# Gated linear attention and a factored feed-forward layer on eight cores: the first tile's layer norms staggered with ScalarE's copies, most loads begun past the branch, weight copies stored on arrival

### What is the reference?

```python
def reference(x, W_qkv, conv_w, W_z, W_b, W_a, dt_bias, A_log, W_out, G...):   # x: 4 x 4096 x 1024
    h = layernorm(x)
    mixed = silu(causal_conv4(h @ W_qkv.T, conv_w))          # 3072 channels, 4 taps, per channel
    q, k, v = split(mixed)                                   # 16 heads of 64
    z, beta = h @ W_z.T, sigmoid(h @ W_b.T)
    g = -exp(A_log) * softplus(h @ W_a.T + dt_bias)
    q, k = l2norm(q) * 64 ** -0.5, l2norm(k)
    # per token: S = S * exp(g) + outer(k, v * beta);  o = q @ S
    x = x + (rmsnorm(o) * silu(z)) @ W_out.T
    h = layernorm(x)                                         # real half | imaginary half
    return x + complex_matmul(h, unfold(G...)) + bias
```

### What was edited?

The order of the first tile's start is rewritten. `boot` begins two loads, x's first 128 rows and the identity, ahead of the branch; the other nine are issued in the branch. The copy of the transposed tokens out of PSUM goes from DVE to ACT, in a function of its own, and the four groups' statistics, norms and copies are called in a staggered order. The store of weight block i+2 is issued beside the projection of block i (it was that of block i itself), and the store of a diagonal block is issued when it is built (it was after its convolution). POOL's first four further weight loads wait for the third group of x (it was the fourth).

```diff
--- before.py
+++ after.py
@@ -263,16 +263,8 @@
         begun.add(name)
 
     def boot():
-        for m in range(4):
-            begin(nc.sync, f"qxa{m}", x2[m - 2] if m in (2, 3) else xa[m],
-                  d_x[m * 128:(m + 1) * 128, :])
-        begin(nc.gpsimd, "qwc0", wr[0], d_w[8])
-        begin(nc.gpsimd, "qc0", wab.rearrange("p a b -> p (a b)"), d_wab)
+        begin(nc.sync, "qxa0", xa[0], d_x[0:128, :])
         begin(nc.gpsimd, "qc5", i128b, d_i128)
-        begin(nc.sync, "qc1", i128f, d_i128)
-        begin(nc.sync, "qc2", cw.rearrange("p a b -> p (a b)"), d_cw)
-        begin(nc.sync, "qc3", prow[:, 0:2], d_prow)
-        begin(nc.gpsimd, "qc4", bones32.rearrange("p a b -> p (a b)"), d_bones32)
 
     def emit(NPRE, NOWN):
         NT = NPRE + NOWN
@@ -318,9 +310,18 @@
             Y.need(norm_tok.get(m - 4 if m in (4, 5) else m - 2))
             xa_tok[m] = q_xa[m if m in (2, 3) else m % 2].go(Y, xbuf(m), xrow(m))
 
-        for m in range(4):
-            xa_tok[m] = q_xa[m].tok
-        t_wab, t_i128f, t_cw, t_prow, t_bones32, t_i128b = (q_c[i].tok for i in range(6))
+
+        xa_tok[0] = q_xa[0].tok
+        t_i128b = q_c[5].tok
+        t_wab = q_c[0].go(G, wab.rearrange("p a b -> p (a b)"), d_wab)
+        w0_tok = q_wc[0].go(G, wr[0], d_w[8])
+        xa_tok[1] = q_xa[1].go(Y, xa[1], xrow(1))
+        t_i128f = q_c[1].go(Y, i128f, d_i128)
+        t_cw = q_c[2].go(Y, cw.rearrange("p a b -> p (a b)"), d_cw)
+        xa_tok[2] = q_xa[2].go(Y, xbuf(2), xrow(2))
+        t_prow = q_c[3].go(Y, prow[:, 0:2], d_prow)
+        xa_tok[3] = q_xa[3].go(Y, xbuf(3), xrow(3))
+        t_bones32 = q_c[4].go(G, bones32.rearrange("p a b -> p (a b)"), d_bones32)
         t_sel = cload(Y, sel, d_sel)
         t_mask32 = cload(Y, mask32, d_mask32)
 
@@ -365,8 +366,10 @@
                 wscr_tok[cc] = None
 
         def w_keep(i):
+            if i not in w_tok:
+                return
             u, cc = w_uses[i]
-            if wscr_tok.get(cc) is None:
+            if wscr_tok[cc] is None:
                 Y.need(w_tok[i])
                 wscr_tok[cc] = q_ws[i % NW].go(Y, wscr[cc], wr[i % NW])
 
@@ -385,11 +388,6 @@
                     out=dr[sl].rearrange("p (a b) -> p a b", a=4),
                     in0=i128f[:, None, :].broadcast_to([128, 4, 128]),
                     in1=cw[:, cc, :, None].broadcast_to([128, 4, 128]), op=ALU.mult))
-                dscr_tok[cc] = None
-
-        def d_keep(i):
-            u, cc = d_uses[i]
-            if dscr_tok.get(cc) is None:
                 Y.need(d_tok[i])
                 dscr_tok[cc] = q_ds[i % ND].go(Y, dscr[cc], dr[i % ND])
 
@@ -419,6 +417,15 @@
         def ln1_rstd(m):
             if m < 4 * NT:
                 rs_tok[m] = rstd(bnA[m % 2], st_tok[m])
+
+        first_ps = {}
+
+        def ln1_first(m):
+            k, pb = first_ps[m]
+            S.need(tr_tok[m])
+            tr_tok[m] = ring_free[k] = S.mark(S.e.copy(
+                out=lnxT[0][:, :, m * 128:(m + 1) * 128],
+                in_=pb.rearrange("p (a b) -> p a b", a=8)))
 
         def ln1_norm(m):
             if m >= 4 * NT:
@@ -437,10 +444,8 @@
                     ins = P.e.transpose(out=pb[:, dc * 128:(dc + 1) * 128],
                                         in_=lnx[m % 2][:, dc * 128:(dc + 1) * 128],
                                         identity=i128b)
-                V.need(P.mark(ins))
-                tr_tok[m] = ring_free[k] = V.mark(V.e.tensor_copy(
-                    out=lnxT[0][:, :, m * 128:(m + 1) * 128],
-                    in_=pb.rearrange("p (a b) -> p a b", a=8)))
+                tr_tok[m] = P.mark(ins)
+                first_ps[m] = (k, pb)
                 x_load(m + 4 if m < 2 else m + 2)
                 return
             Y.need(norm_tok[m], stream_done.get(u - 2))
@@ -516,7 +521,7 @@
                                                                    in_=ps[:, 1:4]))
             i, k, ps, t = proj_mm(u, cc)
             proj_tok[(u, cc)] = t
-            w_keep(i)
+            w_keep(i + 2)
             w_issue(i + NW)
             old = pre_user[j]
             pre_user[j] = (u, cc)
@@ -548,7 +553,6 @@
                 ins = P.e.matmul(ps, dr[i % ND][:, tap * 128:(tap + 1) * 128],
                                  pre[:, j, tap:tap + 512], start=(tap == 0), stop=(tap == 3))
             t = conv_tok[(u, cc)] = P.mark(ins)
-            d_keep(i)
             d_issue(i + ND)
             S.need(t, *att_done.get(u - 2, ()))
             silu_tok[(u, cc)] = ring_free[k] = S.mark(S.e.activation(
@@ -1027,13 +1031,15 @@
                     unfolding[0] = None
 
 
-        w_tok[0] = q_wc[0].tok
+        w_tok[0] = w0_tok
         wscr_tok[w_uses[0][1]] = None
-        G.need(xa_tok[3])
+        G.need(xa_tok[2])
         for i in range(1, NW):
             w_issue(i)
         t_bones = cload(G, bones.rearrange("p a b -> p (a b)"), d_bones)
         t_bonesq = cload(G, bonesq.rearrange("p a b -> p (a b)"), d_bonesq)
+        w_keep(0)
+        w_keep(1)
         late = {}
         ffnw = [None]
 
@@ -1041,11 +1047,18 @@
         ln1_rstd(0)
         ln1_stats(1)
         ln1_rstd(1)
-        for m in range(4):
-            ln1_norm(m)
-            if m < 2:
-                ln1_stats(m + 2)
-                ln1_rstd(m + 2)
+        ln1_norm(0)
+        ln1_stats(2)
+        ln1_rstd(2)
+        ln1_norm(1)
+        ln1_first(0)
+        ln1_stats(3)
+        ln1_rstd(3)
+        ln1_norm(2)
+        ln1_first(1)
+        ln1_norm(3)
+        ln1_first(2)
+        ln1_first(3)
         for i in range(ND):
             d_issue(i)
         ln1_stats(4)
```

### What did one profiled run look like?

One profiled execution on the slowest core, in us unless ns is written; L12 is line 12 of the kernel. 1 busy time (PEld: TensorE's weight loads), 2 busy tenths in 40 slices (PEclk: granted clock), 3 DMA queues, 4 the chain that ended last, 5 costly groups with the idle time before them and its releaser, 6 DMA issues.

```text
span 899.8 us, 14152 instructions; the slowest of 8 cores (864.7 to 899.8 us)
## 1 busy us (share of the span) xinstructions
PE 656.8 (73%) x4616; PEld 293.5 (33%) x4616; DVE 414.7 (46%) x681; ACT 338.2 (38%) x587; POOL 195.4 (22%) x231
## 2 busy tenths in 40 slices
PE   0675469999991089998853999869999997644563
PEld 0322134434440044443421444324444443322221
DVE  3533336666660146435410445783555662534432
ACT  0253335575661046454410465332544443111100
POOL 2020000000010000002121230541422551745310
PEclk9987889999996589999975999988999999666777
DMA  6699459989999999978789765866856757444321
GB/s 149 151 203 192 145 127 281 233 225 229 219 224 81 62 199 224 224 203 145 171 205 136 220 159 152 187 177 134 207 140 165 203 138 123 72 106 107 83 82 35
DMA packets 177247, 146.62 MB, mean 163 GB/s; under 512 B 119574, under 2 KB 140268, under 8 KB 177040
## 3 DMA queue, kind: packets, MB, share of 16 engines
q1 hardware_dynamic: 166416, 123.51, 59.1%
q0 software_dynamic: 10752, 22.13, 15.0%
HBM read 111.39 MB, written 18.56 MB: 144 GB/s over the span
## 4 chain that ended last, share of the span: by engine, by line
PE 43%; DMA 23%; DVE 9%; issue 9%; ACT 7%; SPq 7%; POOL 1%; DVEq 0%; ACTq 0%; POOLq 0%
PE pRG L501 22%; DMA dscr<-s_d 6%; PE pRG L548 6%; DMA s_lnxT<-s_lnx 5%; DMA wscr<-s_w 5%; SPq L131 4%; PE pRG L932 3%; PE pA L974 3%; SPq L136 3%; PE pB L932 3%; ACT s_post L554 2%; ACT L554 1%; DMA s_rb<-rscr 1%; DMA s_ktil<-s_post 1%; PE pRG L974 1%
## 5 line engine op out<-in xcount | busy, mean ns | idle before, releaser
L501 PE MATMUL pRG<-s_lnxT,s_w 128*128 128x512 bf16 x1408 | 340.0, 397 | 48.6 <-DMA s_w<-wcat 22.0
L501 PEld LDWEIGHTS pRG<-s_lnxT,s_w 128*128 128x128 bf16 x1408 | 136.8, 101 | 223.8 <-issue 80.6
L548 PE MATMUL pRG<-s_pre,s_d 128*128 128x512 bf16 x608 | 147.8, 382 | 8.6 <-ACT s_post L554 6.8
L554 ACT ACTIVATE s_post<-pRG 128x512 bf16<-128x512 f32 x152 | 86.0, 592 | 32.7 <-PE pRG L548 32.3
L857 POOL TENSOR_TENSOR s_S<-s_S,s_gam 128x512 f32<-128x512 f32 x32 | 33.4, 1045 | 262.5 <-DVE s_S L885 248.3
L525 ACT CAST s_pre<-pRG 128x512 bf16<-128x512 f32 x70 | 41.0, 586 | 121.5 <-PE pRG L501 120.7
L528 DVE CAST s_pre<-pRG 128x512 bf16<-128x512 f32 x82 | 56.3, 689 | 65.4 <-PE pRG L501 65.1
L412 ACT ACT_TABLE_LOAD x32 | 41.1, 1283 | 116.1 <-DVE s_pre L478 91.6
L548 PEld LDWEIGHTS pRG<-s_pre,s_d 128*128 128x128 bf16 x608 | 55.4, 98 | 81.4 <-issue 21.3
L746 DVE TENSOR_TENSOR s_ktil<-s_ktil,s_ekT 128x1024 bf16<-128x1024 bf16 x30 | 46.1, 1536 | 51.0 <-DMA s_ktil<-s_post 51.0
L554 ACT ACT_TABLE_LOAD x32 | 41.1, 1283 | 32.2 <-PE pRG L548 32.1
(11 more groups left out here) (157 smaller groups left out, 745.2 us busy)
## 6 DMA issues: line engine op xcount, KB each, us to landing
s_w<-wscr SPq DMA_DIRECT2D x144, 256.0 KB, 3.6
s_d<-dscr SPq DMA_DIRECT2D x128, 128.0 KB, 4.1
s_xa<-x SPq DMA_DIRECT2D x30, 512.0 KB, 5.2
s_w<-wcat POOLq DMA_DIRECT2D x32, 256.0 KB, 6.1
wscr<-s_w SPq DMA_DIRECT2D x32, 256.0 KB, 5.8
s_x<-x SPq DMA_DIRECT2D x14, 512.0 KB, 6.3
s_rb<-rscr POOLq DMA_DIRECT2D x24, 256.0 KB, 5.4
y<-s_x SPq DMA_DIRECT2D x12, 512.0 KB, 3.0
```

The lines of the kernel that those rows point to most:

```text
L501: ins = P.e.matmul(ps, w[:, dc * 128:(dc + 1) * 128], lnxT[u % 2][:, dc, :], start=(dc == 0), stop=(dc == 7))
L548: ins = P.e.matmul(ps, dr[i % ND][:, tap * 128:(tap + 1) * 128], pre[:, j, tap:tap + 512], start=(tap == 0), stop=(tap == 3))
L554: silu_tok[(u, cc)] = ring_free[k] = S.mark(S.e.activation(out=post[u % 2][:, :, cc * 128:cc * 128 + 128], in_=ps.rearrange("p (a b) -> p ...
```

### How fast was the old version?

| what | value |
|---|---|
| median of 3 runs | 902.59 us |
| lowest, highest | 896.23, 908.62 us |
| the profiled execution | 901.92 us, span on its slowest core 899.8 us |
| spans of cores 0 to 7 | 899.8, 899.3, 884.0, 867.7, 883.2, 864.7, 896.7, 899.8 us |
| granted TensorE clock, cores 0 to 7 | 0.895, 0.882, 0.899, 0.905, 0.893, 0.907, 0.889, 0.882 |
| busy on the profile's page | PE 73%, DVE 46%, ACT 38%, POOL 22% |
| chain that ended last | PE 43%, DMA 23%, DVE 9%, issue 9%, ACT 7%, SP's queue 7% |
| of it by line | PE L501 22%, `dscr<-s_d` 6%, `s_lnxT<-s_lnx` 5%, `wscr<-s_w` 5% |

### What happened to the run time?

Run time went down by 4.7%.

| what | before | after |
|---|---|---|
| median of 4 runs | 903.17 us | 864.11 us |
| lowest, highest | 896.23, 908.62 us | 861.07, 903.72 us |
| the profiled execution, its span | 901.92, 899.8 us | 864.25, 862.7 us |
| spans of the even cores 0, 2, 4, 6 | 899.8, 884.0, 883.2, 896.7 us | 862.7, 852.5, 860.0, 850.7 us |
| spans of the odd cores 1, 3, 5, 7 | 899.3, 867.7, 864.7, 899.8 us | 824.4, 828.1, 827.5, 829.3 us |

The ratio is 0.9532, with a 95% interval of 0.9469 to 0.9595: the change made the kernel 4.7% faster.

The account below looks back on a forecast made before the run. The prediction took a queue, with waits for stores to land, to bound the first tile. Gains of 21 us there and 4 us at the start, 25 together, took 902.6 to about 877 us, range 854 to 893.

Parts of the forecast that it names:

- The bottleneck: First tile: loads and builds wait for stores to land; core 7's DVE waits 29.1 us, POOL 29.3 us, overlapping.
- landings would come to lie under matmuls: First tile: diagonal stores start six blocks sooner, weight stores two, so most landings fall under matmuls that run anyway.
- The sum for an odd core: Slowest odd core, 29 to 120 us: 33.5 us PE idle and some 7 us slow clock; 25 us gain including the start.
- 21 from the first tile: First tile of the slowest odd core: about half of 41 us comes back; diagonal building, evictions and transposes stay.
- 4 from the start: Start: four transposes lie 11 us apart; ACT copying and DVE going straight to the next statistics take 4 us off.
- The even cores have more to win, so they should not set the end afterwards: Even cores' projections wait 36.8 us for first weight loads, part of it behind large loads at that tile's end.
- The way to the other side: SP waits for a load just issued, holding transposes and scratch loads; about 896 us, within 2% (chance of within 2%: 0.29).

### Why was the prediction right, and where it was wrong?

**The main cause is the diagonal store issued when its block is built.** With that alone the kernel took 877.4 us against 909.5, 3.5% less (ratio 0.9655, interval 0.9536 to 0.9774), where the whole change brought 4.7% and 4.9% on two chips. Before, the store was issued behind the convolution, and the next build in its slot waited for it to land: 21.0 us of DVE's time on cores 0 and 2 and 29.1 on core 7, of which 3.0, 1.4 and nothing are left with that store alone. The first tile of cores 2 and 4 fell from 140.7 and 142.7 us to 125.9 and 125.1, and to 122.3 and 124.9 with the whole change. These are the cores to read it from, because their 2 MB load of the output weights landed in 22 us before, and in 22 and 23 with that store alone. Core 0's larger fall, from 155.1 to 126.3 us, also holds that load, which took 38.1 us there before and 22.2 then. So 15 to 18 of the 31 us of the diagonal store are shown as its own; why the load landed sooner beside it on cores 0 and 6 was not found.

**The bottleneck was named rightly.** The prediction said that a queue and not an engine bounds the first tile, and that landings would come to lie under matmuls. PE's idle time on core 7 from 29 to 120 us fell from 33.5 to 18.1 us, and the granted clock of the two later stretches rose from 0.79 and 0.78 to 0.94 and 0.89. On the odd cores, which the prediction reckoned with, it takes both stores, as it said: their first tile took 81 to 85 us before, 76 to 81 with the diagonal stores moved alone, 80 to 82 with the weight stores alone, and 68 to 70 with both. With one moved, the wait for the other stayed: on core 7 POOL waited 36.1 us for weight stores in the first case, and DVE 31.0 us for diagonal stores in the second.

**The sum for an odd core was too small, because it stopped behind the first tile.** It gave 25 us, 21 from the first tile and 4 from the start. The first tile brought 13 to 19 us on the four odd cores and the start 5 to 6. Tile 5, in which the odd cores use the remaining blocks for the first time, runs through the same stores and brought 16 to 20 us more, which the sum did not have. Cores 3 and 5, where the output weights landed in 15 us before as well, won 39.6 and 37.2 us in all. Core 7 won 70.5, since its tile 3 also got 30.5 us shorter when that load landed in 14.4 us instead of 47.8.

**"The even cores have more to win, so they should not set the end afterwards" is the step that failed.** They set it: 850 to 863 us against 820 to 834 us on the odd cores. Where the load of the output weights was not late, the even cores won less and not more: 31.5 and 23.2 us (cores 2 and 4) against 39.6 and 37.2 (cores 3 and 5). The step rested on PE's wait of 36.8 us for first weight loads on core 0, of which it put a part down to large loads at the tile's end; 19.4 us of it was one wait beside the late load, and cores 2 and 4 waited 23.4 and 22.9 us. It also read one execution's odd spans (899 us on cores 1 and 7) as their work; it was their work and a late landing, and cores 3 and 5, at 865 to 868 us, showed the work alone. In 18 executions of the kernel before, 33 of 72 odd spans were over 885 us, and an odd core ended 12 of the 18. So the total was set by cores that the sum was not made for, and the forecast of 877 us was 13 us too long. That it came so near is in part luck.

**The start is worth more than the 4 us it was given.** The four transposes came 3.4 us closer, as forecast, and the body's first instruction on core 7 came at 7.35 us instead of 10.12, which was not counted; the first projection came 5.5 us sooner there and 5.0 on core 0. Beyond that, moving nine loads past the branch took the late landing from the odd cores: with that half alone they took 860 to 879 us in all 16 core spans, with the other half alone 872 to 910. By itself this leaves the time unchanged (ratio 0.997, interval 0.988 to 1.006), since the even cores are as slow. With both stores moved and the old start, the ratio was 0.9609 where the new start has 0.9515, some 8 us, though the intervals overlap. Taking the late landing away by another means, the load in eight pieces, made the kernel before 1.8% faster and left 33 us between the two kernels where there were 44; that difference of 11 us is not clear of noise. How loads begun ahead of the branch can slow one that is issued some 260 us later was not found. Nor was what makes it land late on the even cores, which happened with the old start and with the new: both stay open.

**The way to the other side did not come.** It said that SP would now wait for a load just issued, that the stalls would only change their name, and that the time would be about 896 us, 0.7% less. With the weight stores moved alone something like it was measured, 0.8% less (ratio 0.9924, interval 0.9859 to 0.9989) with the waits for diagonal stores as long as before. With the whole change the stalls went: on core 7 POOL's wait for weight stores fell from 29.3 to 8.4 us, and DVE's for diagonal stores from 29.1 to nothing.

### What carries over to other kernels?

When a buffer is reused only after its copy has landed, issue the copy as soon as the buffer is filled, not when its reader is done: the landing then lies under the reader. Where two kinds of stores share one queue that issues in order, move both before judging: on the odd cores here either alone brought 0 to 8 us of the first tile and both 13 to 16. And where cores end within a few per cent, compare several cores tile by tile before saying which of them sets the end or what a part is worth: here two odd cores were 32 to 35 us longer than their like for one late load, and core 0's first tile 14 us longer than core 2's.

### What did the runs show of the hardware?

On the eight cores of one execution of the kernel before, the same 2 MB load landed in 14.5 to 47.8 us, and with both stores moved and the old start in up to 56.6 us. While the slow one ran, core 7 moved little: in this row of its stretches before, the last number is GB/s, with PE busy 0.70 of 37 us.

```profile
280.00:317.00 37.00, 0.70 (x20) 0.62 (x24) 3.36 (x6) 1.78 (x3) 1.03 (x1) 0.50 1.14 63
```

The clock stood at 0.50 there, the lower of its two levels, 1.2 GHz; PE had been busy 0.3 of the 6 us before. SP issued one transposing transfer in that time, and the issue alone took 33.1 us on core 7 and 21.2 us on core 1, where the load was late, against 1.8 us on cores 3 and 5. Cut into eight pieces of 256 KB, spread over four stages, the same bytes landed in 7.4 us a piece on core 7, and the kernel before became 1.8% faster. The Trainium skill, page "DMA: Bandwidth & Descriptors", section "Rules for kernel authors", says to coalesce many small transfers into one large one, and that under 64 KB most of the time is overhead. These pieces are above that size, and in the kernel before the one large load was the slower choice beside other traffic; in the changed kernel the two could not be told apart (ratios 0.9462 and 0.9515, intervals overlapping). The pieces were also spread in time, so that size and time of issue are not told apart.
